# Context and keys' weights loaded ahead of x, and the first products reordered, in a gated cross-attention kernel

## The diff under test

SyncE loads ctx and the first keys' weights ahead of x, and the first half of the first values' weights ahead of the first queries' weights. TensorE turns ctx first, makes the first keys, then turns x, makes half of the first values (chunks 0 and 1), the first queries, and behind the second pair of queries the other half of the values. The first keys and first queries are made pass by pass: all high by high products of the four chunks, then those with the low part of the tokens, then those with the low part of the weights, with a wait ahead of each. ScalarE and VectorE take their parts in the new order. The identity products go from 6 and 3 to 6, 6 and 2.

```diff
--- before.py
+++ after.py
@@ -38,7 +38,7 @@
 SCALE = 1.0 / float(np.sqrt(np.float32(D)))
 MASKED = -2.0 ** 126
 
-WARM = (6, 3)
+WARM = (6, 6, 2)
 SLOTS = 4
 SLOT_W = C * QW
 
@@ -254,8 +254,6 @@
                 sp.dma_start(to, what).then_inc(slot_in[n % SLOTS], 16)
 
             for t in range(TILES):
-                sp.dma_start(x_sb[:, t, :], x_v[:, t, :]).then_inc(x_in[t], 16)
-            for t in range(TILES):
                 sp.dma_start(ctx_sb[:, t, :], ctx_v[:, t, :]).then_inc(c_in[t], 16)
 
             def load_part(n, j, parts, signal):
@@ -266,9 +264,11 @@
 
             load_part(0, 0, KU, early_in["K"])
             load_part(0, 1, KU, slot_in[0])
+            for t in range(TILES):
+                sp.dma_start(x_sb[:, t, :], x_v[:, t, :]).then_inc(x_in[t], 16)
+            load_part(1, 0, 2, early_in["V"])
             load_part(2, 0, PAIRS, early_in["Q"])
             load_part(2, 1, PAIRS, slot_in[2])
-            load_part(1, 0, 2, early_in["V"])
             load_part(1, 1, 2, slot_in[1])
             load(3)
             sp.dma_start(mask_i[:, :], mask).then_inc(mask_in, 16)
@@ -470,20 +470,20 @@
 
             act.wait_ge(warm_ok, 1)
             nc.scalar.activation(warm_out[:, :], warm[:, :], ACT.Sqrt)
-            for t in range(TILES):
-                high_x(t)
             high_ctx(0)
             high_ctx(1)
             high("K", 0, 0)
             high("K", 0, 1)
+            high("V", 0, 0)
+            roots(0, TILES, 1)
+            for t in range(TILES):
+                high_x(t)
             high("Q", 0, 0)
             high("Q", 0, 1)
-            roots(0, TILES, 1)
-            high("V", 0, 0)
+            high("V", 0, 1)
             act.wait_ge(rows_t, 1)
             tables(cos_k_t, sin_k_t, st_b, k_table_ok)
             empty_unit(0)
-            high("V", 0, 1)
             act.wait_ge(rows_q_t, 1)
             tables(cos_q_t, sin_q_t, res_b[0], q_table_ok)
             high("Q", 1, 0)
@@ -598,6 +598,37 @@
                         ins = passes(q_b[p][:, h * TOK:(h + 1) * TOK],
                                      (wq_hi[:, g % 2, p, c, cols], wq_lo[:, g % 2, p, c, cols]),
                                      (xt_hi[:, c, :], xt_lo[:, c, :]), c == 0, c == C - 1)
+                ins.then_inc(q_done, 1)
+
+            def by_pass(to, w, moving, moving_lo, w_lo, count):
+
+                (w_hi, w_low), (m_hi, m_low) = w, moving
+                for c in range(C):
+                    nc.tensor.matmul(to, w_hi[:, c], m_hi[:, c, :], start=c == 0, stop=False)
+                pe.wait_ge(moving_lo, TILES)
+                for c in range(C):
+                    nc.tensor.matmul(to, w_hi[:, c], m_low[:, c, :], start=False, stop=False)
+                pe.wait_ge(w_lo, count)
+                for c in range(C):
+                    ins = nc.tensor.matmul(to, w_low[:, c], m_hi[:, c, :], start=False, stop=c == C - 1)
+                return ins
+
+            def first_keys():
+                pe.wait_ge(c_hi, TILES)
+                for h in range(KU):
+                    pe.wait_ge(w_hi_ok["K"], h + 1)
+                    ins = by_pass(kv_b[:, h * TOK:(h + 1) * TOK], (wk_hi[:, h], wk_lo[:, h]), (ct_hi, ct_lo), c_lo,
+                                  w_lo_ok["K"], h + 1)
+                ins.then_inc(k_done, 1)
+
+            def first_queries():
+                pe.wait_ge(x_hi, TILES)
+                pe.wait_ge(w_hi_ok["Q"], 1)
+                for h in range(2):
+                    cols = slice(h * D, (h + 1) * D)
+                    ins = by_pass(q_b[0][:, h * TOK:(h + 1) * TOK],
+                                  (wq_hi[:, 0, 0, :, cols], wq_lo[:, 0, 0, :, cols]), (xt_hi, xt_lo), x_lo,
+                                  w_lo_ok["Q"], 1)
                 ins.then_inc(q_done, 1)
 
             def project_unit(j):
@@ -626,6 +657,19 @@
                                      (wv_hi[:, c, :], wv_lo[:, c, :]), c == 0, c == C - 1)
                     ins.then_inc(v_done, 1)
 
+            def first_values():
+                pe.wait_ge(w_hi_ok["V"], 1)
+                for t in range(TILES):
+                    toks = slice(t * P, (t + 1) * P)
+                    for c in range(2):
+                        nc.tensor.matmul(unit_b[1 + t][:, :], ct_hi[:, c, toks], wv_hi[:, c, :], start=c == 0, stop=False)
+                        nc.tensor.matmul(unit_b[1 + t][:, :], ct_lo[:, c, toks], wv_hi[:, c, :], start=False, stop=False)
+                pe.wait_ge(w_lo_ok["V"], 1)
+                for t in range(TILES):
+                    toks = slice(t * P, (t + 1) * P)
+                    for c in range(2):
+                        nc.tensor.matmul(unit_b[1 + t][:, :], ct_hi[:, c, toks], wv_lo[:, c, :], start=False, stop=False)
+
             def project_first_values(j):
 
                 pe.wait_ge(w_lo_ok["V"], j + 1)
@@ -696,24 +740,24 @@
             for _ in range(WARM[0]):
                 nc.tensor.matmul(q_b[0][:, 0:P], ident[:, :], ident[:, :], start=True, stop=True)
             for t in range(TILES):
-                pe.wait_ge(xn_ok, t + 1)
-                turn_tile(res_b, xn, t, x_turned)
-            for t in range(TILES):
                 pe.wait_ge(c_in[t], 16)
                 turn_tile(o_b, ctx_sb, t, c_turned)
             for _ in range(WARM[1]):
                 nc.tensor.matmul(q_b[0][:, 0:P], ident[:, :], ident[:, :], start=True, stop=True)
-            pe.wait_ge(c_lo, TILES)
-            project_unit(0)
+            first_keys()
+            for _ in range(WARM[2]):
+                nc.tensor.matmul(q_b[0][:, 0:P], ident[:, :], ident[:, :], start=True, stop=True)
+            for t in range(TILES):
+                pe.wait_ge(xn_ok, t + 1)
+                turn_tile(res_b, xn, t, x_turned)
+            first_values()
+            first_queries()
             for t in range(TILES):
                 pe.wait_ge(rows_in[t], 16)
             turn_rows(st_b, rows, rows_t)
-            pe.wait_ge(x_lo, TILES)
-            project_q(0, 0)
+            project_q(0, 1)
             pe.wait_ge(rows_q_ok, TILES)
             turn_rows(res_b[0], rows_q, rows_q_t)
-            project_q(0, 1)
-            project_first_values(0)
             project_first_values(1)
             for p in range(PAIRS):
                 project_q(1, p)
@@ -968,6 +1012,9 @@
             chain(pos_link, nc.vector.tensor_tensor(pos_neg[:, :], pos_neg[:, :], pos_i[:, :], ALU.add))
             nc.vector.tensor_scalar(pos_c[:, :], pos_neg[:, :], 0, MAX_POS - 1, ALU.max, ALU.min).then_inc(pos_ok, 1)
             for t in range(TILES):
+                low_turned(ct_lo, ct_hi, o_b, t, c_hi, c_lo)
+            low_keys(0)
+            for t in range(TILES):
                 dve.wait_ge(x_in[t], 16)
                 ins = nc.vector.bn_stats(stats[:, t, :], x_sb[:, t, :])
             chain(norm_link, ins)
@@ -978,22 +1025,18 @@
                 nc.vector.tensor_scalar(xn[:, t, :], x_sb[:, t, :], mean_var[:, t, 0:1], None,
                                         ALU.subtract).then_inc(xn_ok, 1)
             variance(0, TILES)
+            low("V", 0, 0)
+            inverse_roots(norm_link)
             for t in range(TILES):
                 low_turned(xt_lo, xt_hi, res_b, t, x_hi, x_lo)
-            for t in range(TILES):
-                low_turned(ct_lo, ct_hi, o_b, t, c_hi, c_lo)
-            low_keys(0)
             low("Q", 0, 0)
             low("Q", 0, 1)
-            inverse_roots(norm_link)
             for t in range(TILES):
                 dve.wait_ge(rows_in[t], 16)
                 nc.vector.tensor_scalar(rows_q[:, t, :], rows[:, t, :], norm[:, 2, t:t + 1], None,
                                         ALU.mult).then_inc(rows_q_ok, 1)
+            low("V", 0, 1)
             cos_k(0)
-            low("V", 0, 0)
-            low("V", 0, 1)
-
             dve.wait_ge(mask_in, 16)
             nc.vector.tensor_scalar(cap[:, :], mask_i[:, :], 0, MASKED, ALU.is_equal, ALU.mult).then_inc(cap_ok, 1)
             low("Q", 1, 0)
```

## What the kernel has to compute

```python
# x, ctx: (32, 64, 512); Wq: (512, 32*128); Wk, Wv: (512, 8*128); Wo: (32*128, 512)
def attn(query, ctx):                       # query = layernorm(x)
    q = heads(query @ Wq)                   # 32 heads of 128
    k = heads(ctx @ Wk)                     # 8 heads, each for 4 query heads
    v = heads(ctx @ Wv)
    q = q * cos + rotate_half(q) * sin      # cos, sin: rows of a table, by position
    k = k * cos + rotate_half(k) * sin
    scores = where(mask == 0, -1e9, q @ k.T / sqrt(128))
    return softmax(scores) @ v @ Wo
x = x + tanh(g_xattn) * attn(layernorm(x), ctx)
x = x + tanh(g_ffn) * (layernorm(x) @ W_ffn)   # W_ffn: int8 of -1, 0, 1, tiled 8 times
```

## Baseline

| | |
|---|---|
| time, median of 3 runs (lowest to highest) | 164.16 us (164.13 to 164.28) |
| profiled execution: its own time, span of its slowest core | 164.38 us, 162.6 us |
| spans of the 8 cores | 161.0 to 162.6 us |
| granted TensorE clock, mean of a core | 0.989 to 1.000 |
| PE busy | 154.3 us (95%), 1034 instructions |
| DVE, ACT, POOL busy | 120.6, 94.8, 84.3 us (74%, 58%, 52%) |
| PE's share of the chain that ended last | 92% |
| moved by DMA | 23.18 MB, mean 143 GB/s |

### One profiled run, no edit

The page is one execution under the profiler, slowest core; times in us unless marked ns, Lnnn a source line. Parts: engine busy times, 40 slices in busy tenths (PEclk is TensorE's granted clock), DMA queues, the critical chain, the costliest instruction groups (busy, mean ns, idle before and its releaser), DMA issues.

```text
span 162.6 us, 2723 instructions; the slowest of 8 cores (161.0 to 162.6 us)
## 1 busy us (share of the span) xinstructions
PE 154.3 (95%) x1034; PEld 137.5 (85%) x1034; DVE 120.6 (74%) x176; ACT 94.8 (58%) x143; POOL 84.3 (52%) x61
## 2 busy tenths in 40 slices
PE   6589999999999999999999999999999999999991
PEld 6479998999889898997998989979988988878850
DVE  0774799958669999997998478558874836965393
ACT  3173869958689638288547381865792447562040
POOL 1700076969809997368009780699499492000011
PEclk9999999999999999999999999999999999999999
DMA  4999966999225049956397708016520000000003
GB/s 132 183 220 388 244 238 241 336 267 230 99 42 216 4 135 295 269 210 194 109 256 232 242 4 256 2 28 234 155 103 4 0 0 2 0 6 0 0 0 129
DMA packets 5437, 23.18 MB, mean 143 GB/s; under 512 B 880, under 2 KB 1648, under 8 KB 3376
## 3 DMA queue, kind: packets, MB, share of 16 engines
q1 hardware_dynamic: 5040, 22.61, 47.1%
q0 software_dynamic: 96, 0.26, 0.4%
q10 hardware_dynamic: 288, 0.13, 0.3%
HBM read 22.48 MB, written 0.52 MB: 142 GB/s over the span
## 4 chain that ended last, share of the span: by engine, by line
PE 92%; DMA 2%; DVE 2%; ACT 1%; issue 0%; DVEq 0%; SPq 0%
PE bank L574 25%; PE bank L576 24%; PE bank L575 24%; PE bank L651 9%; PE bank L679 4%; PE bank L580 2%; DMA x_sb<-in_x 2%; PE bank L661 2%; PE bank L806 1%; PE bank L796 1%; PE bank L587 1%; DVE stats L972 0%; DVE ct_lo L890 0%; DVE wk_lo L898 0%; ACT ct_hi L395 0%
## 5 line engine op out<-in xcount | busy, mean ns | idle before, releaser
L574 PE MATMUL bank<-xt_hi,wq_lo 128*128 128x256 f32 x128 | 36.8, 288 | 0.0
L576 PE MATMUL bank<-xt_hi,wq_hi 128*128 128x256 f32 x128 | 36.0, 282 | 0.0
L575 PE MATMUL bank<-xt_lo,wq_hi 128*128 128x256 f32 x128 | 36.0, 281 | 0.0
L339 POOL TENSOR_TENSOR q_swap<-q_swap,sin_q_t 128x512 f32<-128x512 f32 x16 | 21.5, 1346 | 25.2 <-ACT q_swap L395 25.2
L351 POOL TENSOR_TENSOR q_rot<-q_cos,q_swap 128x512 f32<-128x512 f32 x16 | 27.4, 1715 | 1.4 <-POOL q_swap L339 0.2
L574 PE MATMUL bank<-wo_hi,o_lo 128*128 128x512 f32 x64 | 26.4, 413 | 0.0
L575 PE MATMUL bank<-wo_lo,o_hi 128*128 128x512 f32 x64 | 25.3, 396 | 0.0
L576 PE MATMUL bank<-wo_hi,o_hi 128*128 128x512 f32 x64 | 25.3, 395 | 0.0
L575 PEld LDWEIGHTS bank<-xt_lo,wq_hi 128*128 128x128 f32 x128 | 24.2, 189 | 0.0
L576 PEld LDWEIGHTS bank<-xt_hi,wq_hi 128*128 128x128 f32 x128 | 24.1, 188 | 0.0
L574 PEld LDWEIGHTS bank<-xt_hi,wq_lo 128*128 128x128 f32 x128 | 24.0, 188 | 0.1
(11 more groups left out here) (131 smaller groups left out, 302.5 us busy)
## 6 DMA issues: line engine op xcount, KB each, us to landing
stage<-in_wo SPq DMA_DIRECT2D x8, 1024.0 KB, 6.0
stage<-in_wq SPq DMA_DIRECT2D x7, 1024.0 KB, 7.2
stage<-in_wk SPq DMA_DIRECT2D x3, 512.0 KB, 7.9
stage<-in_wq SPq DMA_DIRECT2D x2, 512.0 KB, 11.2
stage<-in_wv SPq DMA_DIRECT2D x2, 512.0 KB, 13.5
stage<-in_wv SPq DMA_DIRECT2D x1, 1024.0 KB, 4.7
x_sb<-in_x SPq DMA_DIRECT2D x2, 256.0 KB, 3.3
ctx_sb<-in_ctx SPq DMA_DIRECT2D x2, 256.0 KB, 6.3
```

The costliest lines, as they stand in the source:

```text
L339: nc.gpsimd.tensor_tensor(sw, sw, across(sin_q_t, 2), ALU.mult).then_inc(q_sin_ok, 1)
L574: nc.tensor.matmul(to, a_lo, b_hi, start=start, stop=False)
L575: nc.tensor.matmul(to, a_hi, b_lo, start=False, stop=False)
L576: return nc.tensor.matmul(to, a_hi, b_hi, start=False, stop=stop)
```

## On the chip

The edit cost 1.0% of the run time.

The changed kernel takes 166.16 us (median of 10 runs) where the kernel before took 164.34 us beside it (164.16 us in the first three runs). The ratio is 1.0101, with a 95% interval of 1.0074 to 1.0128: slower by 1.0%. The profiled execution took 165.34 us, with a slowest core of 163.5 us. Every ratio in this document leaves out the executions in which the cores of a die ran at a granted clock of about 0.83 and took some 180 us, and those more than 1.5% above the fastest of the same kernel.

The account below looks back on a forecast made before the run. TensorE was taken to bound the kernel. Starting scores 1.9 us earlier, less late query rows, left 0.6 us, or up to 2.5 us with sooner loads; 1.3 us was taken, giving 162.9 us, range 161.4 to 164.6 us.

Parts of the forecast that it names:

- The keys start early, and that is not yet the gain: Kernel start: keys run from about 8.5 to 11.5 us, not 12.54 to 16.99; TensorE then waits for values' weights until 15.1 us.
- Behind that wait TensorE's fixed list of 18.0 us runs without a gap, so the scores could start at 33.1 us: From 15.1 us to the first scores: the same TensorE work as before, 18.0 us, so scores start 1.9 us earlier.
- The late query rows cost about 1.3 us of the gain: Ahead of first scores: rows turned at 24.5 us, last POOL rotation ends near 34.6 us, scores at 34.4 us, 0.6 us earlier.
- A gain of 1.3 us, between 0.6 and 2.5 us: Start of first scores: 0.6 us earlier by the steps, up to 2.5 us if loads land sooner; 1.3 us taken between.
- Each load lands when the load in its place landed before: Load queue: keys' second half takes the 9.31 us landing, values' first weights the 14.07 us landing of the queries' first half.
- The core of the profile before stands for all: Up to the first scores: times came from one profile, with the first real product at 12.54 us and work until 34.99 us.
- The strongest way to a slower time, stalls on POOL's shifted chain, 165.0 us: Later rotations on POOL end after TensorE needs the scores; stalls cost 0.8 us more than gained; chance of slower 0.16.
- Later stages keep what the start gives: Behind the start: later stages have slack to keep the 1.3 us gain, since TensorE waits nowhere there.

## Afterwards

### Why the prediction was wrong

The main cause of the 1.0%: in the new order the first scores no longer hang on TensorE's list but on two loads that land late. On four cores, the slowest among them, a chain of 21.6 us starts with the landing of the first half of the values' weights (copy at 14.45 us, first scores at 36.03 us). On the other four a chain of 18.3 us starts with the landing of the first half of the queries' weights (17.25 to 35.51 us on one of them). The values' half is complete only with the 2 MB that stand in the queue up to its end, the queries' half with 2.5 MB, where it needed 2 MB before. The kernel before had late landings too, but on no core did TensorE wait more than 0.4 us in all between 16 us and the first scores. The first scores start at 33.5 to 36.0 us over the cores, against 33.5 to 35.0 us before, and the slowest core sets the time. With the values' half moved 512 KB further back, by exchanging it with the queries' half, the ratio rose from 1.010 to 1.032.

A part of both chains is the turning of the queries' table rows behind the second pair of queries. With it ahead of that pair the chains were 21.0 and 17.6 us, 0.6 us shorter, and the ratio fell from 1.0101 (1.0074 to 1.0128) to 1.0044 (1.0016 to 1.0072). That is 0.9 us, more than the 0.6 us of the chain, but the intervals allow for either.

The steps of the prediction, of 162.9 us:

- *The keys start early, and that is not yet the gain.* Right. On the slowest core they started at 9.12 us instead of 12.54 us, and TensorE then waited until 15.56 us for the values' weights; 15.1 us was forecast.
- *Behind that wait TensorE's fixed list of 18.0 us runs without a gap, so the scores could start at 33.1 us.* Wrong, and the first step that failed. TensorE was no longer the limit. The first queries' third pass waited for the low part of their weights until 20.14 us, and group 1's queries waited 1.0 us for VectorE to read the first ones. VectorE had taken the low part of the values, five small operations for x's norm, both low parts of x and then the low part of the queries, one behind the other from 15.54 to 20.09 us. The forecast laid out TensorE's list and ScalarE's tables, and not VectorE's list. A kernel in which VectorE makes the low parts of x and of the queries ahead of the values' was not run.
- *The late query rows cost about 1.3 us of the gain.* The mechanism was right, the size about twice what was measured: the forecast put the last rotation off by 1.8 us and the scores by 1.3 us, and moving the rows shortened the chain by 0.6 us. Its start was off too: the rows were turned at 25.46 us and not at about 24.5 us, since the values started 0.5 us later and the first queries had waited for VectorE. The last rotation ended at 36.0 us and not at 34.6 us. So the first scores, forecast at 34.4 us on the slowest core, came at 36.03 us. The forecast's own two figures do not fit together either, as scores at 34.4 us would start ahead of the rotation's end at 34.6 us that they need.
- *A gain of 1.3 us, between 0.6 and 2.5 us.* The steps added up to 0.6 us. The 2.5 us came from loads that might land sooner, and no row stands behind it. The values' half did land up to 2.6 us sooner than forecast on half of the cores, but 0.4 us later on the slowest core, which counts.
- *Each load lands when the load in its place landed before.* Nearly right for the values' first half, and not carried on to the load behind it. The values' half was forecast at 14.07 us, the latest of the eight cores in that place before, and came by 11.5 to 12.1 us on one core of each neighbouring two and by 13.3 to 14.45 us on the other. The queries' weights behind it got no time in the forecast. They came by 14.9 to 15.25 us and by 16.6 to 17.25 us, where they had come by 12.0 to 14.1 us before, and on half of the cores they started the chain.
- *The core of the profile before stands for all.* It was that kernel's slowest core, with first scores at 34.99 us. On it the keys started at 12.54 us and took 0.21 us a product at first, where 0.12 us was the later pace. Two other cores had slow keys too, but from 11.51 us on, and the rest kept 0.12 us. These seven had first scores at 33.5 to 34.4 us, so most of what that one core could gain was not to be had on them.
- *The strongest way to a slower time, stalls on POOL's shifted chain, 165.0 us.* That is the path that came, as the last rotation on POOL released the first scores. But it was longer than that, at 166.16 us, and its head was the landings, which this way did not name.
- *Later stages keep what the start gives.* Right: 127.4 to 127.8 us from the first scores to the end in both kernels, and 127.4 to 127.6 us on the slowest cores of the experiments.

What the rest is made of, 0.44% (0.16 to 0.72) once the rows are turned early, is shown in part. The median core is then 0.3 us faster than before and the slowest 0.55 us slower, so it is spread between cores. That the kernel before hid the late landings behind TensorE's full list is read from the traces; no run tested it by itself. Why one of two neighbouring cores gets 361 GB/s from 9 to 12 us and the other 212 is not settled; holding back the loads behind the queries' first weights left it as it was (352 and 166 GB/s, a spread of 2.9 us between the cores), and in the kernel before the same two cores had 223 and 358 GB/s. The Trainium skill, HBM Reference, Specifications (TRN2), says that two cores of a domain share its bandwidth. The traces agree so far that the unequal cores come as neighbours, with 361 + 212 = 573 GB/s between them; the page's share of about 358 GB/s for each core with both streaming was not what the slower one had.

Putting the values' first half back behind the queries did not cure it: that kernel took 1.0116 (1.0083 to 1.0150) of the time before, and 1.0079 (1.0031 to 1.0127) with the queries' table rows turned early as well. So the values' place is not at fault by itself. In those kernels the keys' table rows were turned behind the first queries, and VectorE took the low parts of the values only behind the keys' rotation. On some cores TensorE also worked at the lower clock behind a wait for weights: in the first of the two one core had no product from 8 to 10 us and ran the keys at a granted clock of 0.50, and in the second two cores ran the first queries at 0.21 us a product and had their first scores at 35.7 and 35.9 us, the others at 33.8 to 34.6 us. Whether the new order pays with the keys' rows turned early too stays open.

### What to carry to other kernels

An early start of the busiest engine is worth only what its last input allows: follow each other engine's list, in its order, from the landing of the load to the first product that needs it, before taking the busiest engine's list as the bound. A step of 0.4 us that only feeds another engine (here the turned table rows) belongs ahead of a long run of products, not behind it; its move shortened the path by 0.6 us. A load moved up in the queue moves the others back: give each of them its new landing and follow what hangs on it. Where 8 cores must all end, put no load deep in the queue at the head of a chain, and read its landing on every core; the slowest counts.

### What the runs showed of the hardware

Two neighbouring cores with the same program and the same queue moved 361 and 212 GB/s from 9 to 12 us, and the second 176 GB/s from 12 to 15 us, in the profile after; in a later kernel it was 352 and 166 GB/s, and in the profile before 223 and 358 GB/s. In the profile after the same load of 512 KB was copied from 11.5 us on the earliest core and from 14.45 us on the latest.

With the values' half exchanged with the queries' in the queue, TensorE's granted clock fell to 0.50 (1.2 GHz) on the core that had no product from 14 to 16 us and stayed near it until 22 us, so that the twelve products of the values' first half took 4.9 us (17.49 to 22.38 us); at the full clock they took 2.9 us on core 1 of the kernel after (15.56 to 18.47 us). The wait for the late load was so paid more than once. The Trainium skill, TensorE: Matmul & The Clock Gate, section HAM oscillation — how this bites in real kernels, tells of a wait for a load behind which the next products start at the lower clock; these rows agree with it.
